# Order of the second batch's loads, of the first batch's lora sums, and the banks of the last token block

### What does this kernel compute?

```python
x = x + (einsum('bnh,boh->bno', x, W[subj]) + b[subj])            # layer 0
h = relu(x @ W1[lang] + b1[lang]); y = x + h @ W2[lang] + b2[lang] # layer 1
x = x + layernorm(y) * gamma[lang] + beta[lang]
h = gelu(x @ fc1_w.T + fc1_b)                                     # layer 2, 1024 hidden
x = x + concat(h @ fc2_w.T + fc2_b, h @ experts_w[exp].T + experts_b[exp])
h = relu(x @ wi.T + 2 * x @ common_wi_a.T @ common_wi_b.T         # layer 3, 1024 hidden
         + 2 * x @ experts_wi_a[subj].T @ experts_wi_b[subj].T)
x = x + h @ wo.T + 2 * (the same two lora terms with wo_a, wo_b)
```

### Which lines change?

The transfers of the second batch's lora rows are issued behind those of its expert rows, at one place of SyncE's program. In the first batch, the turns of wi_1 and wo_1 and the lora sums of both come one round earlier (wi_1 turned in round 13 and summed in 15, wo_1 turned in 15 and summed in 17), and the turn of the second batch's expert rows one round later. In the last phase, the sums of the fourth token block are kept in a PSUM bank of `pairs`, and the output is added and stored in three parts (blocks 0 and 1, block 2, block 3) in place of two halves.

```diff
--- before.py
+++ after.py
@@ -43,7 +43,7 @@
 PHASES = [(2, 0), (2, 1), (3, 0), (2, 2), (3, 1), (2, 3), (3, 2), (3, 3)]
 CHUNKS = 8
 LAG = 2
-WI_WO_AT = (8, "wi_0"), (11, "wo_0"), (14, "wi_1"), (16, "wo_1")
+WI_WO_AT = (8, "wi_0"), (11, "wo_0"), (13, "wi_1"), (15, "wo_1")
 
 
 def make_plan():
@@ -84,9 +84,9 @@
         put(at, "w_turn", (0, piece))
     for at, name in ((8, "b0"), (8, "bias"), (6, "w_diag"), (7, "w_adapt"), (10, "w_fold"), (10, "w_fold_lo"), (10, "b_fold")):
         put(at, name, 1)
-    for at, piece in ((12, "wi_0"), (14, "wo_0"), (16, "wi_1"), (18, "wo_1")):
+    for at, piece in ((12, "wi_0"), (14, "wo_0"), (15, "wi_1"), (17, "wo_1")):
         put_lora_sum(at, 0, piece)
-    for at, piece in ((9, "w0"), (22, "fc2_1")):
+    for at, piece in ((9, "w0"), (23, "fc2_1")):
         put(at, "blocks_turn", (1, piece))
     for at, piece in ((12, "w0"), (24, "fc2_1")):
         put(at, "w_hi", (1, piece))
@@ -420,6 +420,14 @@
                 return merged[:, 0, k * TOKENS:(k + 1) * TOKENS]
             return pair(("ln_out", t))[:, k * TOKENS:(k + 1) * TOKENS]
 
+
+        LAST_PARTS = slice(0, 2), slice(2, 3), slice(3, 4)
+
+        def last_sums(i, n=1):
+
+            if i < 3:
+                return acc[:].rearrange("p a n -> p (a n)")[:, i * D:(i + n) * D]
+            return pairs[:, 0, 0:D]
 
         def wait_bank(engine, stage, half):
 
@@ -670,6 +678,7 @@
                 name, arg = stage
                 if stage == ("w_lo", (1, "w0")):
                     load_expert_blocks(1)
+                    load_lora(1)
                 elif name == "ln_out" and arg + 2 < TILES:
                     load_x(arg + 2)
                 elif stage == ("x2_tok", 3):
@@ -684,8 +693,6 @@
                     for a in range(QUARTERS):
                         for q in range(QUARTERS):
                             sp.dma_start(token_block(x1_tok[:], q, a), feature_block(arg, a, q)).then_inc(x3_moved, 16)
-                elif stage == ("lora_b_lo", 0):
-                    load_lora(1)
                 elif name == "out":
                     rows = out_rows[arg * TOKENS:(arg + 1) * TOKENS, :]
                     if stage in BY_BLOCKS:
@@ -695,12 +702,10 @@
                             for a in range(QUARTERS):
                                 sp.dma_start(blocks[k, a], as_blocks(out_tok[:])[a * BLOCK:(a + 1) * BLOCK, k]).then_inc(out_stored, 16)
                         continue
-                    for half in range(2):
-                        pair_of = slice(half * BLK // 2, (half + 1) * BLK // 2)
-                        sp.wait_ge(out_copied, half + 1)
-                        sp.dma_start(rows.rearrange("(i p) d -> p i d", p=P)[:, pair_of, :],
-                                     out_tok[:, pair_of, :]).then_inc(out_stored, 16)
-            sp.wait_ge(out_stored, OUT_STORES * (TILES - 1) + 16 * 2)
+                    for n, of in enumerate(LAST_PARTS):
+                        sp.wait_ge(out_copied, n + 1)
+                        sp.dma_start(rows.rearrange("(i p) d -> p i d", p=P)[:, of, :], out_tok[:, of, :]).then_inc(out_stored, 16)
+            sp.wait_ge(out_stored, OUT_STORES * (TILES - 1) + 16 * len(LAST_PARTS))
 
 
         @block.tensor
@@ -897,14 +902,16 @@
                     if ph == LAST:
 
                         for i in range(BLK):
-                            if j == 0 and i % 2 == 0:
+                            if j == 0 and i in (0, 2):
                                 pe.wait_ge(res_full, K * (ph - 1) + i // 2 + 1)
-                            to = acc[:, i // 2, i % 2 * D:(i % 2 + 1) * D]
+                            elif (j, i) == (0, 3):
+                                pe.wait_ge(summed, len(MERGED))
+                            to = last_sums(i)
                             block_hi, block_lo = (h[:, arg % HID_SLOTS, i * P:(i + 1) * P] for h in (hid_hi, hid_lo))
-                            mm(to, block_hi, w_hi[:, j], start=j == 0 and i % 2 == 0, stop=False)
+                            mm(to, block_hi, w_hi[:, j], start=j == 0 and i != 1, stop=False)
                             mm(to, block_hi, w_lo[:, j], start=False, stop=False)
-                            last = mm(to, block_lo, w_hi[:, j], start=False, stop=j == CHUNKS - 1 and i % 2 == 1)
-                            if (j, i) == (CHUNKS - 1, BLK // 2 - 1):
+                            last = mm(to, block_lo, w_hi[:, j], start=False, stop=j == CHUNKS - 1 and i != 0)
+                            if j == CHUNKS - 1 and i in (1, 2):
                                 last.then_inc(acc_full, 1)
                         last.then_inc(down_done, 1)
                         continue
@@ -1260,15 +1267,14 @@
                     s, b = t % RES_SLOTS, t // PER_BATCH
                     if arg == LAST:
                         dve.wait_ge(out_stored, OUT_STORES * out_before(t))
-                        for half in range(2):
-                            if half == 0:
-                                dve.wait_ge(acc_full, arg + 1)
+                        dve.wait_ge(x3_moved, MOVES)
+                        for n, of in enumerate(LAST_PARTS):
+                            if n < 2:
+                                dve.wait_ge(acc_full, arg + n + 1)
                             else:
                                 dve.wait_ge(down_done, CHUNKS * len(PHASES))
-                            if half == 0:
-                                dve.wait_ge(x3_moved, MOVES)
-                            of = slice(half * BLK // 2, (half + 1) * BLK // 2)
-                            v.tensor_tensor(out_tok[:, of], acc[:, half].rearrange("p (i d) -> p i d", d=D), x1_tok[:, of],
+                            sums = last_sums(of.start, of.stop - of.start)
+                            v.tensor_tensor(out_tok[:, of], sums.rearrange("p (i d) -> p i d", d=D), x1_tok[:, of],
                                             ALU.add).then_inc(out_copied, 1)
                         continue
                     if layer == 2:
```

### What did one profiled run look like?

The page is one execution under the profiler, slowest core; times in us unless marked ns, Lnnn a source line. Parts: engine busy times, 40 slices in busy tenths (PEclk is TensorE's granted clock), DMA queues, the critical chain, the costliest instruction groups (busy, mean ns, idle before and its releaser), DMA issues.

```text
span 234.5 us, 3383 instructions
## 1 busy us (share of the span) xinstructions
PE 226.8 (97%) x1146; PEld 189.8 (81%) x1146; DVE 139.4 (59%) x228; ACT 111.0 (47%) x178; POOL 34.4 (15%) x30
## 2 busy tenths in 40 slices
PE   7799999999999999999999999999999999999994
PEld 7799798887888898686898888888888888889993
DVE  1449679688758829947966756272734493226222
ACT  2467864695547743345772634245455452222220
POOL 4124102103004440500000100000023422000000
PEclk9999999999999999999999999999999999999999
DMA  4796574346357552110050013100230002303202
GB/s 139 197 292 109 77 108 107 69 66 101 61 88 120 88 75 37 16 17 1 7 85 0 1 27 49 18 0 0 37 55 0 0 0 36 50 6 60 32 0 89
DMA packets 73747, 13.61 MB, mean 58 GB/s; under 512 B 69355, under 2 KB 73283, under 8 KB 73731
## 3 DMA queue, kind: packets, MB, share of 16 engines
q1 hardware_dynamic: 72002, 12.22, 29.3%
q10 hardware_dynamic: 1600, 1.18, 1.8%
q0 software_dynamic: 128, 0.01, 0.0%
HBM read 10.24 MB, written 2.10 MB: 53 GB/s over the span
## 4 chain that ended last, share of the span: by engine, by line
PE 75%; SPq 15%; issue 3%; DMA 3%; DVE 2%; ACT 1%; DVEq 0%
PE hid_ps L712 11%; PE hid_ps L714 11%; PE hid_ps L713 11%; PE acc L712 9%; PE acc L713 9%; PE acc L714 9%; SPq L608 5%; SPq L556 3%; SPq L536 2%; DMA b_raw<-in_L_cond_b_dram 2%; PE acc L906 2%; PE pairs L717 2%; PE acc L905 2%; PE acc L904 2%; SPq L532 1%
## 5 line engine op out<-in xcount | busy, mean ns | idle before, releaser
L1087 ACT ACTIVATE hid_hi<-hid_ps 128x512 fp32r<-128x512 f32 x32 | 19.1, 596 | 57.0 <-PE hid_ps L714 57.0
L1255 DVE SCALAR_TENSOR_TENSOR hid_lo<-hid_ps,hid_hi 128x512 fp32r<-128x512 f32 x32 | 21.9, 684 | 29.8 <-ACT hid_hi L1087 29.8
L1082 ACT ACTIVATE hid_hi<-hid_ps,bias 128x512 fp32r<-128x512 f32 x32 | 22.0, 688 | 35.4 <-PE hid_ps L714 35.0
L1101 DVE TENSOR_TENSOR hid_lo<-hid,hid_hi 128x512 fp32r<-128x512 f32 x32 | 22.6, 707 | 15.3 <-ACT hid L1085 15.1
L712 PE MATMUL hid_ps<-res_hi,fc_hi 128*128 128x512 f32 x64 | 25.6, 400 | 0.5 <-DVE res_lo L1219 0.4
L712 PE MATMUL hid_ps<-res_hi,wi_hi 128*128 128x512 f32 x64 | 25.5, 398 | 0.5 <-DVE hid_lo L1255 0.5
L712 PE MATMUL acc<-hid_hi,fc_hi 128*128 128x512 f32 x64 | 25.6, 400 | 0.0
L713 PE MATMUL hid_ps<-res_lo,wi_hi 128*128 128x512 f32 x64 | 25.4, 396 | 0.0
L714 PE MATMUL hid_ps<-res_hi,fc_lo 128*128 128x512 f32 x64 | 25.4, 396 | 0.0
L713 PE MATMUL acc<-hid_lo,fc_hi 128*128 128x512 f32 x64 | 25.3, 396 | 0.0
L714 PE MATMUL acc<-hid_hi,fc_lo 128*128 128x512 f32 x64 | 25.3, 396 | 0.0
(11 more groups left out here) (163 smaller groups left out, 441.4 us busy)
## 6 DMA issues: line engine op xcount, KB each, us to landing
out_dram<-out_tok SPq DMA_DIRECT2D x24, 64.0 KB, 2.0
raw<-in_L_cond_fc_w_dram SPq DMA_DIRECT2D x2, 512.0 KB, 5.8
raw<-in_L_cond_wi_dram SPq DMA_DIRECT2D x16, 64.0 KB, 2.3
raw<-in_L_cond_wo_dram SPq DMA_DIRECT2D x32, 32.0 KB, 1.9
x_tok<-in_x_dram SPq DMA_DIRECT2D x16, 64.0 KB, 2.3
x_tok<-x_tok SPq DMA_DIRECT2D x32, 32.0 KB, 2.0
x_tok<-in_x_dram ACTq DMA_DIRECT2D x1, 512.0 KB, 3.5
raw<-in_L_cond_weight_dram SPq DMA_DIRECT2D x2, 256.0 KB, 3.5
```

The costliest lines, as they stand in the source:

```text
L1082: fn(dst, hid_ps[:, arg % 2], ACT.Gelu, bias=bias_fc1(j)).then_inc(hid_hi_s, 1)
L1087: fn(dst, hid_ps[:, arg % 2], ACT.Relu).then_inc(hid_hi_s, 1)
L1101: return v.tensor_tensor(lo, whole, hi.bitcast(F32), ALU.subtract)
L1255: v.scalar_tensor_tensor(out=hid_lo[:, s], in0=hid_ps[:, arg % 2], scalar=0.0, in1=hid_hi[:, s].bitcast(F32), op0=ALU.max, op1=ALU.subtrac ...
```

### How fast was the old version?

| | |
|---|---|
| median of three runs | 235.93 us |
| profiled execution | 236.16 us, its span 234.5 us |
| TensorE matmul busy | 226.8 us (97%) |
| VectorE busy | 139.4 us (59%) |
| ScalarE busy | 111.0 us (47%) |
| granted TensorE clock | 1.00 over the span |
| TensorE waits in the rounds | 0.5 us for hid_lo, 0.4 us for res_lo |
| VectorE waits for the expert rows | 3.6 us, once |
| VectorE waits for the down sums (first residual) | 4.5 us, the longest of three |

### What did the forecast say?

The prediction took TensorE, busy 97% of the span, to bound the kernel. It summed 235.9 - 1.4 (two waits removed) + 0.2 (later res_lo) - 0.1 (smaller last store) = 234.6 us, range 233.8 to 235.7.

### Faster or slower?

New time over old: 1.0059, so slower.

The changed kernel takes 236.92 us (median of 22 runs, 236.62 to 238.89) against 235.82 us of the kernel before (22 runs, 235.21 to 237.09): ratio 1.0059, 95% interval 1.0045 to 1.0074. It is slower by 0.6%, and above the range that was given.

What follows compares the result with a forecast made beforehand.

Steps and rivals of the forecast that it cites:

- I put 0.2 us on that.: Rounds 14 and 15: a transpose and a merge ahead of res_lo make it end about 2.5 us later; 0.2 us lost.
- The first wait of TensorE: TensorE waiting for VectorE's hid_lo: the last lora piece's sum, moved a round earlier, removes it; about 0.77 us gained.
- The second wait: TensorE idle before a res_lo: expert rows issued first land some 12 us earlier and remove it; about 0.65 us gained.
- The end: Final adds and stores: the last add ends no earlier, but the last store carries half the bytes; 0.1 us gained.
- The other side: Late res_lo stalls TensorE a microsecond or more, hid_lo backlog merely moves, third store adds its issue at the end: 236.3 us.

### Why was the prediction wrong?

**The main cause.** The turn and the sum that were moved into round 15 pushed VectorE's low part of the tile's input (res_lo, two halves with both inputs in SBUF) from 76.3 to 78.3 us, on top of a GpSimd subtraction that reads SBUF from 78.4 us on. One half was held until GpSimd was done and took 2.87 us in place of 0.68. TensorE's next matmul started 1.9 us late for it. With all work kept, but GpSimd made to wait until res_lo was done, the kernel took 235.02 us in place of 236.92, and half of res_lo took 0.68 us again though it started as late. With only the two turns put back it took 234.71 us.

**The step that failed: "I put 0.2 us on that."** The prediction said that res_lo would end 2.5 us later, near the time TensorE wants it. Its start did move by 2.05 us, and without the collision it ends at 79.6 us (78.30 plus 1.28), 0.3 us before the product's second half is due at 79.93. So the slack was read well, and the lateness alone did cost 0.2 us: with GpSimd made to wait, the round took 4.42 us against 4.21 with the turns put back. What failed was to take VectorE's duration as fixed while moving it along GpSimd's timeline; what GpSimd did at 78 us was left out of the sum. The term measured 2.1 us (1.9 and 0.2). The kernel before had rows that showed the price, VectorE's and GpSimd's:

```profile
95.74 1.84 DVE L1186 TENSOR_SCALAR var_eps<-mv 128x4 f32<-128x4 f32 x1
...
95.16 2.40 POOL L1311 TENSOR_TENSOR wo_lo<-merged,wo_hi 128x1024 fp32r<-128x1024 f32 x1 [7.50 <-ACT wo_hi L1071]
```

Four elements per partition took 1.84 us, where the same instruction takes 0.17 elsewhere, and GpSimd's subtraction ran from 95.16 to 97.56 us. The Trainium skill, "SBUF — State Buffer", section "Who interferes with whom", counts tensor_scalar among those that can take the shared ports; by that, the trace agrees.

**The first wait of TensorE, near 98 us (for hid_lo, the low part of the hidden values): gone as forecast, 0.78 us gained for 0.77 said.** The prediction put it down to VectorE's backlog with the moved sum in it. That is only part of it: var_eps stood in the same backlog with 1.7 us of waiting for GpSimd (1.84 less 0.17). With the turns and sums back in their old rounds that instruction took 1.85 us and the wait returned; in the changed kernel it takes 0.17 us, as GpSimd is done by then. So the size was hit with part of the cause unseen. Which of the two, sum or collision, would have sufficed alone was not tried. The changed kernel's rows:

```profile
95.31 2.42 POOL L1317 TENSOR_TENSOR wo_lo<-merged,wo_hi 128x1024 fp32r<-128x1024 f32 x1 [11.29 <-ACT wo_hi L1078]
98.61 0.17 DVE L1193 TENSOR_SCALAR var_eps<-mv 128x4 f32<-128x4 f32 x1
```

**The second wait, near 108 us (for the next tile's res_lo): gone, 0.64 us gained for 0.65 said.** But the reason given, that the expert rows land earlier, is only a part. With them issued as late as before and their turn one round later (and the turns of wi_1 and wo_1 put back), 0.43 of the 0.67 us remained, and the kernel took 235.14 us in place of 234.71.

**The end: 0.1 us said, nothing measured.** From the last matmul's start to the end it takes 3.79 us before and after, with a last store of half the bytes and with a third add and a third issue. What each of these is worth was not measured.

**The other side was named and taken too lightly.** The prediction's strongest way to a slower kernel was a late res_lo that stalls TensorE by a microsecond or more, the first wait merely moved, and a third issue at the end. Only the stall came true, so that its 236.3 us lies near the 236.92 measured is in part luck. A slower time by under 1% fell into the 84 in 100 that it gave to all times within 1%, but its range ended at 235.7, below the time of the kernel before.

**The sum by what was measured:** 235.8 + 1.9 (wait) + 0.2 (late first half) - 1.4 (the two old waits) = 236.5 us; executions without the low clock take 236.8 in the median. 0.3 us stay open. In 6 of 22 executions TensorE's mean clock is lower and the time 1.5 us longer in the median; in the profiled one, which is one of them, the clock fell to half behind the 1.9 us wait, and that cost 1.6 us.

### What carries over to other kernels?

When work of VectorE is moved in time, lay GpSimd's timeline beside it: an instruction of VectorE that reads two operands from SBUF can be held until a GpSimd instruction is done, here 2.2 us more for 0.68 us of work. A tensor_scalar with one operand was held too (1.84 us for 0.17). Such a hold shows as a long duration, not as idle time or as a wait, so compare the minimum, median and maximum of each group of instructions before and after. If the order can't be changed, let GpSimd wait on the urgent result: one added wait took the kernel from 236.92 to 235.02 us here.

### What did the runs show of the hardware that was not expected?

- VectorE and GpSimd hold each other up until the other's instruction is done: 2866 ns for 684 (res_lo), 2.85 and 2.89 us for 0.69 (hid_lo), 1.84 us for 0.17 (var_eps), and GpSimd 2.7 to 2.9 us for 2.4. The two-input instructions that were held ended 0.54 to 0.55 us after GpSimd's, for 0.68 us of work. VectorE's transposes and its instructions with one input in PSUM kept their times beside the same GpSimd instruction (1.24, 1.23 and 0.68 us).
- A single wait of 1.9 us in an otherwise full TensorE was followed by over 3 us at half the granted clock (1.2 of 2.4 GHz) in the profiled execution, which cost nearly as much again (1.6 us). Not every execution pays it: a lowered mean clock (0.990 to 0.993) shows in 11 of the 32 executions of the two kernels that have this wait, and in 3 of 83 executions with a recorded clock of the kernels that don't. The Trainium skill, "TensorE: Matmul & The Clock Gate", section "What's actually happening", says that the clock is set by how busy the engine has been recently, and that the moment at which this is judged is not tied to the program's start. That some executions pay and others don't would fit with this; no run here tests it.
